# The same instructions in new orders on the four compute queues of a cross-attention and soft mixture-of-experts block

### What does this kernel compute?

```python
# x, ctx: (4, 512, 512). mu (512, 16, 128), W1 (16, 512, 128), W2 (16, 128, 512)
xn = layernorm(x)
x  = x + tanh(g_xattn) * einsum('emk,enk->emn', fp8_roundtrip_1x128(xn), fp8_roundtrip_128x128(ctx))
y  = layernorm(x)
x_ln = layernorm(y) * gamma + beta
x_n, mu_n = l2norm(x_ln, -1) * scale, l2norm(mu, 0)
logits   = einsum('bnd,des->bnes', x_n, mu_n)
dispatch = softmax(logits, axis=1)                    # over the tokens
combine  = softmax(logits.reshape(B, N, E*S), -1)     # over all slots
slot_in  = einsum('bnd,bnes->besd', x_ln, dispatch)
h        = gelu(einsum('besd,edh->besh', slot_in, W1) + b1)
slot_out = einsum('besh,ehd->besd', h, W2) + b2
out      = x + tanh(g_ffn) * einsum('bsd,bns->bnd', slot_out.reshape(B, E*S, D), combine)
```

### What does the change do?

Every call of the kernel before is still made, with the same operands, buffers and waits; only the order in which each of GpSimd, ScalarE, VectorE and TensorE takes them differs, and the loops over the experts are written out. SyncE's order is the same. `LAG` is 7, `LEFT` 9, `LAST` 12, `NG` 4, `EARLY` 3.

```diff
 # GpSimd
             low_w1(pool, nc.gpsimd, 0, 0)
+            split_w2(0)
+            low_mu(pool, nc.gpsimd, 0, 0)
             root(0, 3, x_var_done, x_rstd_done)
             low_w1(pool, nc.gpsimd, 0, 1)
             low_w1(pool, nc.gpsimd, 0, 2)
             low_w1(pool, nc.gpsimd, 0, 3)
+            root(1, 1, var_done, rstd_done)
             low_w1(pool, nc.gpsimd, 1, 0)
-            root(1, 1, var_done, rstd_done)
...
+            low_mu(pool, nc.gpsimd, 3, 2)
+            split_w2(2)
+            split_w2(3)
+            split_w2(4)
+            low_mu(pool, nc.gpsimd, 3, 3)
             split_w2(5)
-            for k in range(KD):
-                low_mu(pool, nc.gpsimd, 3, k)
             split_w2(6)
-            mu_root(3)
 # ScalarE
             bound(NT + 1)
+            high_mu(0, 0)
             centre_x(2)
-            high_w1(1, 0)
             dequant_x(1)
...
+            high_w1(3, 1)
+            exp(0)
+            high_w1(3, 2)
+            square_mu(1, 3)
+            exp(1)
+            split_e(0)
+            high_mu(1, 3)
+            split_e(1)
+            exp(2)
+            square_mu(2, 0)
+            exp(3)
+            square_mu(2, 1)
+            square_mu(2, 2)
+            split_e(2)
+            split_e(3)
+            exp(4)
+            square_mu(2, 3)
+            high_mu(2, 0)
+            high_mu(2, 1)
+            split_e(4)
+            exp(5)
+            high_w1(3, 3)
+            gelu(0)
+            split_e(5)
+            high_mu(2, 2)
+            high_mu(2, 3)
+            split_z(7 - LAG)
+            exp(6)
...
             split_e(E - 1)
-            nc.scalar.activation(scrap[:, 0, 0:1], mhalf[:, 0:1], ACT.Gelu)
             split_z(LEFT)
             split_z(LEFT + 1)
+            nc.scalar.activation(scrap[:, 0, 0:1], mhalf[:, 0:1], ACT.Gelu)
+            gelu(NG - 1)
             act.wait_ge(mass_turned, 1)
             nc.scalar.activation(mass_parts[:, :], bank["turn0"][0:3 * E, 0:OWN], ACT.Copy).then_inc(massT_hi_done, 1)
             split_z(LEFT + 2)
-            gelu(NG - 1)
 # VectorE
+            scale_logits(0)
+            scale_logits(1)
+            split_eT(0)
+            low_e(0)
+            scale_logits(2)
+            scale_logits(3)
+            split_eT(1)
+            low_e(1)
...
+            scale_logits(15)
+            low_e(14)
+            slot_mean(NG - 1, 0)
             low_e(E - 1)
+            low_z(LEFT)
             repeat_mass()
-            slot_mean(NG - 1, 0)
-            low_z(LEFT)
+            split_eT(15)
+            slot_mean(NG - 1, 1)
             low_z(LEFT + 1)
-            slot_mean(NG - 1, 1)
 # TensorE
             project(1, 1)
+            product(3)
             turn_u(2)
-            product(3)
             project(1, 2)
...
-            for i in range(E):
-                late = i >= LAG and i % G == G - 1
-                if i >= LAG and not late:
-                    combine(i - LAG)
-                logits(i)
-                if i >= 1:
-                    turn_e(i - 1)
-                if late:
-                    combine(i - LAG)
-                if i >= 2:
-                    slots(i - 2)
-                if LAG <= i < LAG + NT:
-                    project(i - LAG, EARLY)
-                if i == E - 1:
-                    turn_e(E - 1)
-                if i >= LAG:
-                    expand(i - LAG)
+            logits(0)
+            logits(1)
+            logits(2)
+            turn_e(0)
+            turn_e(1)
+            logits(3)
+            logits(4)
+            turn_e(2)
+            slots(0)
+            slots(1)
+            turn_e(3)
+            logits(5)
+            slots(2)
+            turn_e(4)
+            slots(3)
+            logits(6)
+            turn_e(5)
+            slots(4)
+            logits(7)
+            combine(7 - LAG)
...
+            turn_e(12)
+            combine(14 - LAG)
+            expand(11 - LAG)
+            logits(14)
+            expand(12 - LAG)
+            expand(13 - LAG)
+            slots(12)
+            turn_e(13)
+            combine(15 - LAG)
+            turn_e(14)
+            logits(15)
+            expand(14 - LAG)
+            slots(13)
+            turn_e(15)
             combine(LEFT)
             slots(E - 2)
+            expand(15 - LAG)
             combine(LEFT + 1)
             slots(E - 1)
+            expand(LEFT)
             turn_masses()
-            expand(LEFT)
             combine(LEFT + 2)
             expand(LEFT + 1)
             masses()
+            expand(LEFT + 2)
             combine(LAST)
-            expand(LEFT + 2)
             combine(LAST + 1)
-            expand(LAST)
             combine(LAST + 2)
             combine(LAST + 3)
+            expand(LAST)
             expand(LAST + 1)
-            for t in range(OT):
-                expand(E - 2, (t,))
-                expand(E - 1, (t,))
+            expand(E - 2, (0,))
+            expand(E - 2, (1,))
+            expand(E - 1, (0,))
+            expand(E - 1, (1,))
```

More of the change, by code:

```diff
@@ L413, in _ @@
             low_w1(pool, nc.gpsimd, 1, 3)
-            root(1, 2, var_done, rstd_done)
             low_w1(pool, nc.gpsimd, 2, 0)
             low_w1(pool, nc.gpsimd, 2, 1)
+            root(1, 2, var_done, rstd_done)
             low_w1(pool, nc.gpsimd, 2, 2)
             low_w1(pool, nc.gpsimd, 2, 3)
-            low_mu(pool, nc.gpsimd, 0, 0)
+            split_w2(1)
+            root(1, 3, var_done, rstd_done)
+            inverse_length(0)
+            inverse_length(1)
             low_mu(pool, nc.gpsimd, 0, 1)
+            mu_root(0)
@@ L421, in _ @@
             low_mu(pool, nc.gpsimd, 0, 2)
-            root(1, 3, var_done, rstd_done)
-            for t in range(NT):
-                inverse_length(t)
+            inverse_length(2)
+            inverse_length(3)
             low_mu(pool, nc.gpsimd, 0, 3)
-            mu_root(0)
-            split_w2(0)
-            split_w2(1)
-            for k in range(KD):
-                low_mu(pool, nc.gpsimd, 1, k)
+            low_mu(pool, nc.gpsimd, 1, 0)
+            low_mu(pool, nc.gpsimd, 1, 1)
@@ L431, in _ @@
+            low_mu(pool, nc.gpsimd, 1, 2)
+            low_w1(pool, nc.gpsimd, 3, 0)
+            low_w1(pool, nc.gpsimd, 3, 1)
+            low_mu(pool, nc.gpsimd, 1, 3)
+            low_w1(pool, nc.gpsimd, 3, 2)
             mu_root(1)
[L432 to L435, removed]
             mu_root(2)
-            for e in range(2, 5):
-                split_w2(e)
+            low_mu(pool, nc.gpsimd, 2, 0)
@@ L439, in _ @@
+            low_mu(pool, nc.gpsimd, 2, 1)
+            low_w1(pool, nc.gpsimd, 3, 3)
+            low_mu(pool, nc.gpsimd, 2, 2)
+            low_mu(pool, nc.gpsimd, 2, 3)
+            mu_root(3)
+            low_mu(pool, nc.gpsimd, 3, 0)
+            low_mu(pool, nc.gpsimd, 3, 1)
+            low_mu(pool, nc.gpsimd, 3, 2)
[3 more added lines that the diff above has]
+            low_mu(pool, nc.gpsimd, 3, 3)
             split_w2(5)
-            for k in range(KD):
-                low_mu(pool, nc.gpsimd, 3, k)
@@ L442, in _ @@
             split_w2(6)
-            mu_root(3)
-            for e in range(7, E):
-                split_w2(e)
+            split_w2(7)
+            split_w2(8)
+            split_w2(9)
+            split_w2(10)
+            split_w2(11)
+            split_w2(12)
+            split_w2(13)
+            split_w2(14)
+            split_w2(15)
         @block.scalar
@@ L600, in _ @@
             bound(NT + 1)
+            high_mu(0, 0)
             centre_x(2)
-            high_w1(1, 0)
             dequant_x(1)
+            split_y(0, 0)
+            keep_u(0)
+            keep_x(1)
             scale_blocks(NT + 2)
             bound(NT + 2)
-            keep_x(1)
-            split_y(0, 0)
-            keep_u(0)
+            high_w1(2, 0)
+            high_w1(2, 1)
+            dequant_x(2)
+            high_w1(1, 0)
+            split_y(0, 1)
             centre_x(3)
-            dequant_x(2)
-            split_y(0, 1)
             high_w1(1, 1)
-            high_w1(1, 2)
-            squares(0)
             keep_x(2)
-            high_w1(1, 3)
             split_y(0, 2)
@@ L620, in _ @@
             bound(NT + 3)
-            high_w1(2, 0)
-            high_w1(2, 1)
+            high_w1(1, 2)
+            square_mu(0, 0)
+            high_w1(1, 3)
             dequant_x(3)
+            high_w1(2, 2)
+            high_w1(2, 3)
+            keep_x(3)
             split_y(1, 0)
             keep_own(1)
[L626 to L630, removed]
-            squares(1)
-            square_mu(0, 1)
@@ L633, in _ @@
[L633 to L637, removed]
+            square_mu(0, 1)
+            square_mu(0, 2)
+            split_y(1, 1)
+            squares(0)
+            squares(1)
             squares(2)
             square_mu(0, 3)
+            keep_u(2)
+            high_mu(0, 1)
             split_y(1, 2)
+            split_y(2, 0)
             keep_u(3)
```

(226 more changed lines are left out.)

### What did one profiled run look like?

The page is one execution under the profiler, slowest core; times in us unless marked ns, Lnnn a source line. Parts: engine busy times, 40 slices in busy tenths (PEclk is TensorE's granted clock), DMA queues, the critical chain, the costliest instruction groups (busy, mean ns, idle before and its releaser), DMA issues.

```text
span 186.7 us, 2522 instructions; the slowest of 8 cores (185.4 to 186.7 us)
## 1 busy us (share of the span) xinstructions
PE 174.7 (94%) x804; PEld 130.7 (70%) x804; DVE 119.0 (64%) x265; ACT 108.6 (58%) x238; POOL 91.0 (49%) x101
## 2 busy tenths in 40 slices
PE   3799789999999999999999799999999999989992
PEld 2245344457668777888888688888888888888671
DVE  2988875898366284378685865473545666788423
ACT  3587679777974249373499642638913337473310
POOL 2344217790986873937009712305973134414860
PEclk9999999999999999999999999999999999999999
DMA  6899999100006059600721972010205111021212
GB/s 161 252 232 264 365 326 295 40 0 0 5 0 225 0 170 290 218 0 0 264 76 15 252 298 58 2 56 0 56 14 102 56 56 53 7 56 56 67 47 112
DMA packets 6302, 21.22 MB, mean 114 GB/s; under 512 B 738, under 2 KB 738, under 8 KB 4754
## 3 DMA queue, kind: packets, MB, share of 16 engines
q1 hardware_dynamic: 6288, 21.07, 37.3%
q10 hardware_dynamic: 2, 0.00, 0.0%
HBM read 20.55 MB, written 0.52 MB: 113 GB/s over the span
## 4 chain that ended last, share of the span: by engine, by line
PE 77%; ACT 8%; DMA 4%; DVE 3%; issue 3%; POOL 2%; POOLq 1%; SPq 1%; ACTq 0%; DVEq 0%
PE bank_logits L981 24%; PE bank_slots L981 9%; PE bank_acc L981 9%; PE bank_turn L981 6%; PE bank_slots L1115 4%; PE bank_logits L1034 4%; PE bank_turn L1100 4%; PE bank_z L1023 4%; DMA mu_rows<-ctx_w 3%; PE bank_slots L1023 3%; PE bank_slots L1034 2%; ACT wts_hi L521 2%; PE bank_slots L1116 2%; PE bank_z L981 2%; DMA w_raw<-w 1%
## 5 line engine op out<-in xcount | busy, mean ns | idle before, releaser
L385 POOL TENSOR_SCALAR w_hi<-w_raw 128x512 fp32r<-128x512 f32 x16 | 10.4, 650 | 41.3 <-PE bank_acc L981 40.6
L274 POOL TENSOR_TENSOR wts_lo<-wts_raw,wts_hi 128x512 fp32r<-128x512 f32 x16 | 20.9, 1335 | 14.5 <-ACT wts_hi L521 14.5
L562 ACT ACTIVATE e_hi<-bank_turn 128x512 fp32r<-128x512 f32 x16 | 9.5, 595 | 24.8 <-PE bank_turn L1100 24.8
L269 POOL TENSOR_TENSOR wts_lo<-wts_raw,wts_hi 128x512 fp32r<-128x512 f32 x16 | 20.3, 1301 | 5.0 <-ACT wts_hi L521 2.9
L981 PE MATMUL bank_logits<-uT_hi,wts_hi 128*128 128x512 f32 x56 | 22.2, 396 | 0.0
L981 PE MATMUL bank_logits<-uT_lo,wts_hi 128*128 128x512 f32 x56 | 21.9, 391 | 0.0
L981 PE MATMUL bank_logits<-uT_hi,wts_lo 128*128 128x512 f32 x56 | 21.9, 391 | 0.0
L387 POOL TENSOR_TENSOR w_lo<-w_raw,w_hi 128x512 fp32r<-128x512 f32 x16 | 20.9, 1309 | 1.3
L762 DVE TENSOR_TENSOR l_scaled<-bank_logits,inv_bc 128x512 f32<-128x512 f32 x14 | 9.7, 691 | 14.1 <-PE bank_logits L981 14.1
L521 ACT ACTIVATE wts_hi<-wts_raw 128x512 fp32r<-128x512 f32 x32 | 18.3, 621 | 0.0
L1115 PE MATMUL bank_slots<-y_parts,e_hi 128*128 128x256 f32 x64 | 16.5, 335 | 0.0
(11 more groups left out here) (195 smaller groups left out, 443.6 us busy)
## 6 DMA issues: line engine op xcount, KB each, us to landing
wts_raw<-w SPq DMA_DIRECT2D x4, 1024.0 KB, 12.4
wts_raw<-mu SPq DMA_DIRECT2D x4, 1024.0 KB, 7.0
w_raw<-w SPq DMA_DIRECT2D x16, 256.0 KB, 2.7
mu_rows<-mu_by_slot SPq DMA_DIRECT2D x4, 1024.0 KB, 7.9
mu_rows<-ctx_w SPq DMA_DIRECT2D x4, 256.0 KB, 5.5
b_bc<-b SPq DMA_DIRECT2D x4, 256.0 KB, 12.9
x_own<-x SPq DMA_DIRECT2D x2, 256.0 KB, 6.6
gam_bet<-gains SPq DMA_DIRECT2D x1, 512.0 KB, 11.8
```

Of the source, the lines that this page charges most:

```text
L269: eng.tensor_tensor(wts_lo[:, place, cols], wts_raw[:, place, cols], wts_hi[:, place, cols].bitcast(F32), ALU.subtract).then_inc(w1_lo_don ...
L274: eng.tensor_tensor(wts_lo[:, place, cols], wts_raw[:, place, cols], wts_hi[:, place, cols].bitcast(F32), ALU.subtract).then_inc(mu_lo_don ...
L385: nc.gpsimd.tensor_scalar(w2_hi[:, e % W2_SLOTS, :], w2_raw[:, e % 2, :], 1.0, 1.0, ALU.mult, ALU.mult).then_inc(w2_hi_done, 1)
```

### What were the times without the change?

| | us |
|---|---|
| time, median of 3 runs (lowest to highest) | 208.9 (208.68 to 209.24) |
| the profiled execution: its own time | 188.5 |
| the profiled execution: its span, slowest core | 186.7 (cores 185.4 to 186.7) |
| TensorE busy | 174.7 (94% of the span), 804 products |
| TensorE weight loads | 130.7 (70%) |
| VectorE busy | 119.0 (64%), 265 instructions |
| ScalarE busy | 108.6 (58%), 238 instructions |
| GpSimd busy | 91.0 (49%), 101 instructions |
| DMA, bytes moved | 21.22 MB |

### What was predicted before the run?

TensorE was taken to bound the kernel, idle only 3.3 us from 62 to 184 us. Gaps 1.5 plus tail 0.3 minus new waits 0.4 gave 1.4 us, from 208.9 to 207.5 us, 8 in 10 between 205.6 and 209.4.

### Faster or slower?

The edit cost 9.9% of the run time.

| | before | new order |
|---|---|---|
| median of 20 runs (lowest to highest), us | 208.69 (189.21 to 209.24) | 208.37 (207.60 to 209.88) |
| profiled execution, its own time | 188.5 | 209.68 |
| its span, slowest core | 186.7 | 207.9 |
| spans of its other cores | 185.4 to 186.3 | 184.1 to 206.4 |

The medians differ by 0.15%. The ratio formed for this pair is 1.0989 (95% interval 1.0918 to 1.106), on its face a tenth slower; it sets two runs of the kernel before (189.21 and 190.37 us), which by their times had no pair of cores at a lowered clock, against runs of the new order, and all 20 of those had such a pair. How much of this is the order's doing is the question of the experiments.

The account below looks back on a forecast made before the run.

Parts of the forecast that it names:

- from 208.9 to 207.5 us: Whole kernel: the summed saving of 1.4 us taken off the time before, 208.9 us.
- Most of TensorE's gaps ahead of 171 us would close: TensorE, 62 to 171 us: spread ScalarE work and early logits(0) to logits(2) save 1.5 of 2.1 us idle.
- The tail would win 0.3 us: After expand(9), W2's splits and transfer: six last matmuls instead of nine save 0.8 us, later release costs perhaps 0.5.
- 0.4 us given back to new small waits: Whole new order: new orders also bring new small waits, for which 0.4 us is taken back.
- z round trip between two combines: Four combines ahead of expand(12): two banks, guessed about 1 us; split of expert 15 released perhaps 0.5 us later.
- In the first 62 us I see no new wait.: First 62 us: GpSimd takes W2's first split and a mu block early, fitting 1.5 us idle before 37.7 us.
- The way I named for a slower time: logits(4): mu's second-group rounding behind split_e(0) in ScalarE, 2 us late there and in later groups, gives about 211 us.

### Why was the prediction wrong?

**The main cause of the measured outcome is TensorE's granted clock, not the order.** In the profiled execution of the new order four of eight cores worked at 0.81 of full clock from about 28 to 188 us and took 206 to 208 us, while the other four took 184.1 to 186.4 with the same program. All 20 runs had such a pair of cores, so the time was 208.37 us; 18 of 20 runs of the kernel before took 207.87 to 209.24 us, and the medians are 0.15% apart. The ratio of 1.0989, new order over before, comes from the two runs of before (189.21 and 190.37 us) that by their times had none. Run again unchanged on two chips in later sessions, and compared there over runs without such a pair, the new order measured 0.9801 (0.9766 to 0.9835) and 0.9866 (0.9819 to 0.9913) of the kernel before. That the kernel before falls as well was seen on the three chips of the later runs: 6 of its 33 runs took 207.9 to 210.2 us, against 2 of 12 of the new order. That the two fall equally often is not shown to better than such counts, and the unchanged new order did not run on the one of these chips on which the kernel before fell most (5 of 11 runs). The change added a pause of TensorE at 28 to 31 us, and that pause is not needed for the fall: the kernel before fell without it, the new order with its mu block put back fell in 3 of 13 runs, and in the profiled execution three of the four slowed cores fell ahead of their pause. What sets off the fall stays open.

**The step that failed first: "from 208.9 to 207.5 us", a saving at full clock taken off a time that was not at full clock.** The profile of before had a span of 186.7 us and an own time of 188.5 beside a measured 208.9. I took the 20 us between as something outside the kernel. They were the clock: the first profile came from one of the few executions without a lowered pair, and a core at 0.81 spans 22 us more. The 188.5 stood in the table and said that the launch costs 1.8 us, no more. A range that covered both levels would have had to name two times, near 187 and near 208. That 208.37 us lies within 0.9 us of the forecast 207.5 is luck: both stand at the slowed level, which the sum did not know of, and the gain of 1.4 us that it was built on came out as 0.3.

**The size at full clock, forecast as 1.4 us, was about 2.** The medians give 2.4 us (189.38 to 187.0) on one chip and 3.6 (191.63 to 188.05) on another, but on the latter the mean granted clock over all cores was 0.9804 in before and 0.9877 in the new order, and 0.0073 of 188 us is an estimated 1.4 us. Cores with a mean clock of 0.995 or more went from a median of 186.4 us to 184.4 on the first of these chips and from 186.75 to 185.05 on the second. By the terms of the sum, comparing core 0 of before with core 3 of the new order:

- *Most of TensorE's gaps ahead of 171 us would close, 1.5 us.* Right, and credited too low, as all of them did: idle time from 62 to 171 us went from 2.13 to 0.09 us. From the start of the first `logits` to the end of the last one it took 88.75 us before (74.42 to 163.17) and 86.47 after (73.90 to 160.37). 0.56 us of that is work moved behind it (an expand of 1.36 in, a turn and a combine of 0.80 together out), so 1.7 us were won. This is the larger part of the gain.
- *The tail would win 0.3 us, as it "is set by the W2 supply".* The mechanism was wrong. The chain of transfer and split that ended last in before made TensorE wait for 0.23 us on core 0 and not at all on its other seven cores; the rest of its length ran beside products that had to be made anyway. Behind 171 us before was idle for 0.37 + 0.23 us up to its last product. The new order has neither, as the last split is done at 178.79 us, in time, but it has one wait of 0.74 us for z in their place. From the last `logits` to the last product it took 20.28 us before (163.17 to 183.45) and 20.36 after (160.37 to 180.73), with 0.56 us more work in it: 0.5 us won, which is the gap of 0.52 us at 165 us, counted in the first term.
- *0.4 us given back to new small waits in the expert stage, and a "z round trip between two combines" guessed at 1 us.* It came as that one wait of 0.74 us, on every full-clock core in the profiled executions of the new order.
- *"In the first 62 us I see no new wait."* Wrong. I checked when W2 would land, but not when mu would: the early rounding of mu made ScalarE wait up to 3.5 us and TensorE up to 2.4 us. That block alone, put into the order of before, raised the median full-clock core from 186.8 to 188.0 us. Taken out of the new order it lowered that median from 184.5 to 183.8, but the time of the slowest core stayed (ratios 0.9866 and 0.9856); in both profiled executions that core was held up by a dip of the clock instead. Nor does the first stage explain the gain: the first `logits` started at 73.2 to 74.4 us on the eight cores of before and at 73.9 to 74.1 us on three of the four full-clock cores of the new order (76.0 on the fourth). With the expert stage alone in the new order the kernel took 189.11 us beside 191.63 for before; with both stages it took 188.05, but at a mean clock of 0.9877 against 0.9816, so this 1.1 us is not shown to be the order's.

Idle time explains 1.6 of the 2.2 us by which core 3 is shorter than core 0 between its first `logits` and its last product; the other 0.6 are in TensorE's busy time, and why it is shorter is open.

**The way I named for a slower time**, a late rounding for `logits(4)` that would lead to about 211 us, did not come: TensorE was busy in every microsecond from 62 to 106 on core 3.

**At 0.81 little of this gain is left in the time** (208.69 against 208.37 us). The slowed core of the new order has no idle time from 60 to 186 us. It fits that a slower TensorE hides waits on engines that keep their speed, so that there were fewer gaps to close; no trace shows the kernel before at 0.81, so this stays an argument. The early rounding of mu takes something back at this level too: the profiled core that waited 1.8 us behind it and then stood at 0.50 for 3 us spanned 207.9 us, the other three slowed cores 206.1 to 206.4.

The Trainium skill, "TensorE: Matmul & The Clock Gate", section "Seeing it yourself", describes a peak-current limit of 13/16 of the clock (1.95 GHz) once three cores of a die run dense products, held while the load lasts. 13/16 is the 0.81 of these traces, and on cores 0 and 1 it did last nearly as long as the products; in a repeated run of the new order, on a chip of a later session, it was gone at 50 us with TensorE fully busy. The page has the whole die go down; here it was pairs of cores, with the other pair of the same die at 0.98 to 1.00. In both the measurement decides. It also has sustained dense products on all cores budgeted at 1.95 GHz; on the three chips of the later runs 12 of 24, 21 of 25 and 22 of 22 runs of all kernels were without a core held at it.

### What carries over to other kernels?

When the profiled execution's own time is 10% off the measured median, settle that before any sum: compare spans and granted clocks core by core, and predict for both clocks. Compare two kernels by runs beside each other on one chip, and read a ratio only after asking how many runs of either kernel had a lowered clock. An instruction pulled ahead in an in-order queue needs its input's landing time checked, even if the queue looked idle there; and a chain of waits that ends last is worth only what the bottleneck engine waits for it, here 0.23 us, however long its pieces are.

### What did the runs show of the hardware?

- A granted clock of 0.81 takes pairs of cores (0 and 1, 2 and 3, 4 and 5, 6 and 7) together. It starts at 28 to 36 us into this kernel, on most of the cores seen while TensorE is fully busy, and holds for 6 us (cores 6 and 7 of a repeated run of the new order, 36 to 42 us), for 15 (cores 2 and 3 of that run) or for 160 (28 to 188 us). Held for the 160 us it costs 22 us of 184.
- How often a pair is held there differed far more between sessions, at least three of them on different chips, than between programs: 18 of 20 (by their times), 5 of 11, 1 of 11 and 0 of 11 runs of the same kernel before.
- A pause in TensorE can be followed, with a delay, by some 3 us at 0.50, but need not be. Core 2 of the new order was idle for 2.4 us between 28 and 31 us, by the stretches below, and spanned 186.4 us where core 3, with a wait of 0.5 us, spanned 184.1. With 1.7 us of idle time between 22 and 25 us one core of a repeated run had such a dip, and core 3 of the kernel before had none.

```profile
28.00:31.00 3.00, 0.56 (x4) 1.00 1.13 354
31.00:32.00 1.00, 1.00 (x6) 0.95 0.97 248
32.00:35.00 3.00, 3.00 (x5) 0.50 0.36 131
```
